# A generated convolution kernel, its projection and a small tower on eight cores: sums moved to GpSimd, weighted inputs to PSUM, residuals gathered by TensorE

### Which function is being tuned?

```python
# x: 32 sequences x 128 channels x 64 complex coefficients
V = exp(dtA[:, :, None] * arange(1024))
h = 2 * einsum('chn,hnl->chl', C * B * (exp(dtA) - 1) / A, V).real     # per sequence 128 x 1024
y = layernorm(h) @ Win.T + bin                                         # 128 x 128 per sequence: the stream
for l in range(4):                                                     # the tower
    y = y + sconv(silu(layernorm(y))) * scl                            # a scan along the 128 rows
    y = y + silu(layernorm(y) @ W1.T + b1) @ W2.T + b2                 # 512 hidden columns
h = h + layernorm(y) @ Wout.T + bout
h = h + base_and_top2_lora(layernorm(h))                               # 1024 x 1024, 8 experts of rank 16
```

### What was edited?

- `weighted`: the two weighted inputs are written to PSUM banks 3 and 4 and read from there by the first two products of every batch; the write waits for the third group of ScalarE's trigonometry, which uses these banks.
- The sum of each batch but the last is made by GpSimd, after all four products; the last stays on VectorE.
- Squares of blocks 0 and 1 are halved from eight chunks to four by VectorE (after batches 6 and 10); TensorE adds them up later.
- Projections share banks 2 and 7; the last batch is evicted straight into the block, and ScalarE copies it to `kt` afterwards.
- A block's residual is one VectorE instruction on 128 partitions, and TensorE puts the 32-row pieces in the streams' banks (`placed`), behind `late_means(1)`. VectorE no longer writes pieces in the first slots.
- In the tower the hidden pieces take four banks, ScalarE waits for one piece and not for two, and three of the four outer products stand ahead of the scan's product, where two stood.

```diff
-JOINED = 4
+JOINED = 5
+WEIGHTED = 3
 WMEAN, WCEN, FRAC = 1, 1, 3
 FAR_PARTS = (slice(0, 8), slice(8, 15))
-PROJECTED = (4, 5, 3, 7)
-SQUARES = ((2, 0), (2, P), (2, 2 * P), (1, 0))
+PROJECTED = ((2, 0), (2, 129), (2, 258), (7, 0))
+SQUARES = ((2, 388), (2, 389), (2, 390), (1, 0))
 STREAM = (2, 3, 6, 7)
 HIDDEN = (4, 5)
 STATISTICS = (slice(0, 3), slice(3, 4))
-FOLDED = 3
+CHUNKS = (4, 4, 8, 1)
...
-def hidden_at(f):
-    return HIDDEN[f // 2], f % 2 * P
+def hidden_at(k, f):
+    return ((1, P), (4, 0), (5, 0), (0, P))[f] if k < NL * C - 1 else (HIDDEN[f // 2], f % 2 * P)
...
+        def weighted(part):
+            return psum[:, WEIGHTED + part, :].rearrange("p (h c) -> p h c", c=C)
...
-                yield tt(dst.rearrange("p h (a c) -> p h a c", c=C), xw[:, part, t, :].unsqueeze(2).broadcast_to(wide_x),
+                yield tt(dst.rearrange("p h (a c) -> p h a c", c=C), weighted(part)[:, t, :].unsqueeze(2).broadcast_to(wide_x),
...
+            for i in range(BATCHES - 1):
+                pool.wait_ge(s_dq, 4 * (i + 1))
+                tt(much_d[:, 0, i % DB], much_d[:, 0, i % DB], much_d[:, 1, i % DB], ALU.add).then_inc(s_dvm, 1)
...
-                a(in_block(kblk, s), kt[:, :, :, h0:h0 + GH], ACT.Copy).then_inc(s_kb, 1)
-                if s < BATCHES - 1:
+                    a(kt[:, :, :, h0:h0 + GH], in_block(kblk, s), ACT.Copy).then_inc(s_kb, 1)
+                else:
+                    a(in_block(kblk, s), kt[:, :, :, h0:h0 + GH], ACT.Copy).then_inc(s_kb, 1)
                     a(in_block(ksq, s), kt[:, :, :, h0:h0 + GH], ACT.Square).then_inc(s_sq, 1)
...
-                        bank, at = hidden_at(f)
-                        act.wait_ge(t_w1, FC * k + f // 2 * 2 + 2)
+                        bank, at = hidden_at(k, f)
+                        act.wait_ge(t_w1, FC * k + (f + 1 if k < NL * C - 1 else f // 2 * 2 + 2))
...
-            tt(xw[:, 0], xw[:, 0], xt[:, 0], ALU.add)
-            tt(xw[:, 1], xw[:, 1], xt[:, 1], ALU.subtract).then_inc(s_xw, 1)
+            dve.wait_ge(s_trig, 3)
+            tt(weighted(0), xw[:, 0], xt[:, 0], ALU.add)
+            tt(weighted(1), xw[:, 1], xt[:, 1], ALU.subtract).then_inc(s_xw, 1)
...
-                dve.wait_ge(s_dq, 4 * (i + 1))
-                tt(much_d[:, 0, u], much_d[:, 0, u], much_d[:, 1, u], ALU.add).then_inc(s_dvm, 1)
+                if i == BATCHES - 1:
+                    dve.wait_ge(s_dq, 4 * (i + 1))
+                if i == BATCHES - 1:
+                    tt(much_d[:, 0, u], much_d[:, 0, u], much_d[:, 1, u], ALU.add).then_inc(s_dvl, 1)
...
-            def block_residual(b, sequences):
-                for c in sequences:
-                    p = slice(c * BLOCK, (c + 1) * BLOCK)
-                    ins = stt(res[b * BLOCK:(b + 1) * BLOCK, c, :], psum[p, PROJECTED[b], 0:D], rsk[p, 3, b:b + 1],
-                              binb[p, :], ALU.mult, ALU.add)
-                ins.then_inc(s_res, 1)
+            def block_residual(b):
+                bank, at = PROJECTED[b]
+                stt(res[:, b, :], psum[:, bank, at:at + D], rsk[:, 3, b:b + 1], binb[:], ALU.mult,
+                    ALU.add).then_inc(s_res, 1)
...
-                while n:
+                while n >= CHUNKS[b]:
...
+                if i in (6, 10):
+                    fold_squares(i // PER_BLOCK - 1)
...
-                for b, c in PIECES_IN.get(t, ()):
-                    block_residual(b, [c])
...
-                    block_residual(NB - 1, [t + 1])
...
-                pe.wait_ge(s_kb, 4 * (b + 1))
+                bank, at = PROJECTED[b]
+                if b < NB - 1:
+                    pe.wait_ge(s_kb, 4 * (b + 1))
+                else:
+                    pe.wait_ge(s_kb, 4 * (b + 1) - 1)
+                    pe.wait_ge(s_ev, BATCHES)
+                    pe.wait_ge(s_evd, 1)
...
-                if s in (5, 9, 13):
-                    squares(s // PER_BLOCK - 1)
+                if s in (7, 11, 13):
+                    squares({7: 0, 11: 1, 13: 2}[s])
             pe.wait_ge(s_ev, BATCHES - 1)
             late_means(0)
             project(NB - 1)
             squares(NB - 1)
+            def placed(c, blocks):
+                for b in blocks:
+                    ins = mm(psum[b * BLOCK:(b + 1) * BLOCK, STREAM[c], 0:D], ident[:, c * BLOCK:(c + 1) * BLOCK],
+                             res[:, b], start=True, stop=(b == NB - 1), skip_group_check=True)
+                if NB - 1 in blocks:
+                    ins.then_inc(s_placed, 1)
             late_means(1)
+            pe.wait_ge(s_kve, 1)
+            pe.wait_ge(s_res, NB - 1)
+            placed(0, range(NB - 1))
+            pe.wait_ge(s_res, NB)
+            placed(0, [NB - 1])
+            for c in range(1, C):
+                placed(c, range(NB))
...
-                        wait(pe, t_hid, FC * (k - 1) + f + 2 if k else 0)
+                    bank, at = hidden_at(k, f)
+                    if bank == 0:
+                        pe.wait_ge(t_s[0], min(t, NL * C))
...
-                    outer(last, (0, 1))
+                    outer(last, (0, 1, 2))
...
-                    if lay == 0:
-                        pe.wait_ge(s_res, FREED[c])
-                        wait(pe, w_sums, 2 if STREAM[c] == LATE_BANK else 0)
-                        mm(psum[:, STREAM[c], 0:D], ident[:], res[:, c], start=True, stop=False, skip_group_check=True)
...
-                    outer(last, (2, 3))
+                    outer(last, (3,))
```

More of the change, by code:

```diff
@@ L40 @@
 SCALING = 32 / RK
[L41 to L44, removed]
+LATE_BANK = 5
 LATE_CHUNKS = (1, 4, 6, A)
@@ L265, in build_program @@
                                     "numer", "quot", "one", "weight", "xt", "xw"))
-        s_dq, s_dvm, s_kp, s_ev, s_evd = (sem("g_" + n) for n in ("dq", "dvm", "kp", "ev", "evd"))
-        s_wmean, s_wneg, s_wcen, s_winc, s_kb, s_sq, s_proj, s_fold, s_stat, s_cm, s_m2, s_kve, s_krs, s_res = (
-            sem("p_" + n) for n in ("wmean", "wneg", "wcen", "winc", "kb", "sq", "proj", "fold", "stat", "cm", "m2", "ve", "rs", "res"))
+        s_dq, s_dvm, s_dvl, s_kp, s_ev, s_evd = (sem("g_" + n) for n in ("dq", "dvm", "dvl", "kp", "ev", "evd"))
+        s_wmean, s_wneg, s_wcen, s_winc, s_kb, s_sq, s_proj, s_fold, s_stat, s_cm, s_m2, s_kve, s_krs, s_res, s_placed = (
+            sem("p_" + n) for n in ("wmean", "wneg", "wcen", "winc", "kb", "sq", "proj", "fold", "stat", "cm", "m2", "ve", "rs", "res", "placed"))
         s_tab, s_tanh = sem("t_tab"), sem("t_tanh")
@@ L325, in evicted, with evicted_last @@
                     at.rearrange("p (h a b c) -> p h a b c", h=n, a=A, b=2)[:, :, :, half])
+        def evicted_last(half, heads, bank):
+            _, src = evicted(BATCHES - 1, half, heads, bank)
+            dst = in_block(kblk, BATCHES - 1)[half * FINE:(half + 1) * FINE, :, :, heads]
+            return dst.rearrange("p a c h -> p h a c"), src
         def in_block(tile, s):
@@ L467, in slot @@
             def slot(t, stage):
-                if t == LAST_PAIR0 + 1:
-                    front_rstd(0)
                 k = stage[1]
@@ L479, in slot @@
                     tt(rs[:, t % 2, w], ve[:, t % 2, w], powers[:, 0, w], ALU.pow).then_inc(t_rs, 1)
+                if t == LAST_PAIR0 + 1:
+                    front_rstd(0)
                 if t < 3:
@@ L617, in _ @@
                 for half in range(2):
-                    dst, src = evicted(s, half) if s < BATCHES - 1 else evicted(s, half, UPPER)
+                    dst, src = evicted(s, half) if s < BATCHES - 1 else evicted_last(half, UPPER, ROTATED[s % 4])
                     ins = a(dst, src, ACT.Copy)
@@ L888, in block_variances @@
                 dve.wait_ge(s_stat, b.stop)
-                for k in range(b.start, b.stop):
-                    ins = ts(rsk[:, 0, k:k + 1], psum[:, PROJECTED[k], D:D + 1], 1.0, None, ALU.mult)
-                ins.then_inc(s_cm, 1)
+                n = b.stop - b.start
+                bank, at = PROJECTED[b.start]
+                ts(rsk[:, 0, b], psum[:, bank, at + D:at + D + (n - 1) * (D + 1) + 1:D + 1], 1.0, None,
+                   ALU.mult).then_inc(s_cm, 1)
                 dve.wait_ge(s_cm, i + 1)
@@ L895, in block_variances @@
                 bank, at = SQUARES[b.start]
-                n = b.stop - b.start
-                stt(rsk[:, 2, b], psum[:, bank, at:at + n * P:P], EPS, rsk[:, 1, b], ALU.add,
+                stt(rsk[:, 2, b], psum[:, bank, at:at + n], EPS, rsk[:, 1, b], ALU.add,
                     ALU.subtract).then_inc(s_kve, 1)
-            def block_residual(b, sequences):
-                for c in sequences:
-                    p = slice(c * BLOCK, (c + 1) * BLOCK)
-                    ins = stt(res[b * BLOCK:(b + 1) * BLOCK, c, :], psum[p, PROJECTED[b], 0:D], rsk[p, 3, b:b + 1],
-                              binb[p, :], ALU.mult, ALU.add)
-                ins.then_inc(s_res, 1)
+            def block_residual(b):
+                bank, at = PROJECTED[b]
```

(69 more changed lines are left out.)

### What did one profiled run look like?

One profiled execution on the slowest core, in us unless ns is written; L12 is line 12 of the kernel. 1 busy time (PEld: TensorE's weight loads), 2 busy tenths in 40 slices (PEclk: granted clock), 3 DMA queues, 4 the chain that ended last, 5 costly groups with the idle time before them and its releaser, 6 DMA issues.

```text
span 234.4 us, 4455 instructions; the slowest of 8 cores (233.1 to 234.4 us)
## 1 busy us (share of the span) xinstructions
PE 206.2 (88%) x1566; PEld 177.6 (76%) x1566; DVE 195.8 (84%) x515; ACT 133.7 (57%) x342; POOL 77.2 (33%) x123
## 2 busy tenths in 40 slices
PE   0559995998989899779999999989899999999991
PEld 0534575988989897348888888878799999899890
DVE  4999999999999997898898898863979795776851
ACT  5989997897483847357788878754250210301000
POOL 7850000000000001354878788779140120310400
PEclk9999999799999999999999999999999999999997
DMA  4999991000000000000000000000000300202002
GB/s 105 294 309 335 287 366 43 0 3 0 3 3 0 3 1 4 1 0 0 0 3 1 3 1 0 3 1 0 0 3 0 89 3 0 89 4 89 0 0 89
DMA packets 5861, 12.53 MB, mean 53 GB/s; under 512 B 592, under 2 KB 3536, under 8 KB 5328
## 3 DMA queue, kind: packets, MB, share of 16 engines
q1 hardware_dynamic: 5840, 12.26, 16.9%
HBM read 10.16 MB, written 2.10 MB: 52 GB/s over the span
## 4 chain that ended last, share of the span: by engine, by line
PE 58%; DVE 24%; ACT 5%; DMA 4%; issue 4%; SPq 1%; POOL 1%; POOLq 0%; DVEq 0%; ACTq 0%
PE psum L1386 7%; PE psum L1388 7%; PE psum L1387 7%; PE psum L1179 5%; PE psum L1247 4%; DMA wraw<-wcat_t 4%; PE psum L1248 4%; PE psum L1317 3%; DVE scan_c L997 3%; DVE much_d L312 3%; DVE fine_d L315 3%; PE psum L1343 3%; ACT act_s L681 3%; PE psum L1263 3%; DVE scan_s L1001 2%
## 5 line engine op out<-in xcount | busy, mean ns | idle before, releaser
L1247 PE MATMUL psum<-much_d,fine_d 128*64 128x64 f32 x256 | 32.3, 229 | 2.7 <-DVE much_d L883 2.7
L1386 PE MATMUL psum<-wbh,xh 128*128 128x324 f32 (+1 forms) x96 | 33.4, 348 | 0.9 <-DVE xl L1080 0.9
L1388 PE MATMUL psum<-wbh,xl 128*128 128x324 f32 (+1 forms) x96 | 32.5, 338 | 0.0
L1387 PE MATMUL psum<-wbl,xh 128*128 128x324 f32 (+1 forms) x96 | 32.5, 338 | 0.0
L1248 PE MATMUL psum<-much_d,fine_d 128*64 128x64 f32 x256 | 31.6, 226 | 0.0
L1247 PEld LDWEIGHTS psum<-much_d,fine_d 128*64 128x64 f32 x256 | 26.0, 142 | 4.2 <-DVE much_d L883 3.5
L435 POOL TENSOR_TENSOR rsk<-rsk,powers 128x3 f32<-128x3 f32 (+1 forms) x2 | 1.4, 716 | 79.0 <-DVE rsk L897 79.0
L619 ACT ACTIVATE kt<-psum 64x256 f32<-64x256 f32 (+1 forms) x32 | 18.9, 592 | 14.5 <-PE psum L1248 14.3
L1248 PEld LDWEIGHTS psum<-much_d,fine_d 128*64 128x64 f32 x256 | 26.0, 143 | 0.0
L461 POOL TENSOR_TENSOR wbl<-wraw,wbh 128x580 fp32r<-128x580 f32 x16 | 22.6, 1416 | 5.2 <-DVE scan_s L1009 4.7
L1317 PE MATMUL psum<-w,hid 128*128 128x128 f32 x128 | 21.3, 291 | 0.5 <-ACT hid L661 0.5
(11 more groups left out here) (248 smaller groups left out, 506.8 us busy)
## 6 DMA issues: line engine op xcount, KB each, us to landing
wraw<-wcat_t SPq DMA_DIRECT2D x4, 1160.0 KB, 15.2
w<-w_t SPq DMA_DIRECT2D x2, 1024.0 KB, 23.2
out<-h SPq DMA_DIRECT2D x8, 162.0 KB, 4.2
out<-h SPq DMA_DIRECT2D x4, 188.0 KB, 2.8
winm<-win_t SPq DMA_DIRECT2D x1, 512.0 KB, 6.3
woraw<-wout_t SPq DMA_DIRECT2D x1, 512.0 KB, 13.0
lbraw<-lora_b SPq DMA_DIRECT2D x1, 512.0 KB, 13.3
bbase<-bbase_in SPq DMA_DIRECT2D x1, 512.0 KB, 14.5
```

Source lines behind the costliest of these rows:

```text
L1247: mm(o, fine_d[:, s % DB, 0, h], much, start=True, stop=False)
L1386: mm(dst, xh[:, u, k, :], wbh[:, k, o:o + n], start=(k == 0), stop=False)
L1387: mm(dst, xh[:, u, k, :], wbl[:, k, o:o + n], start=False, stop=False)
L1388: return mm(dst, xl[:, u, k, :], wbh[:, k, o:o + n], start=False, stop=(bank == 4 and k == A - 1))
```

### How fast was the old version?

| What | Value |
|---|---|
| median time of 3 runs | 235.85 us (235.81 to 236.12) |
| the profiled execution's own time | 236.22 us |
| its span (slowest core) | 234.4 us; cores 233.1 to 234.4 us |
| granted TensorE clock, cores | 0.977 to 0.991 |
| TensorE / VectorE / ScalarE / GpSimd busy, of the span | 88% / 84% / 57% / 33% |
| first product of batch 0, end of the last sum | 37.74 us, 87.96 us |
| first and last matmul of the batches (`L1247`, `L1248`) | 41.07 us, about 90.4 us |
| 70 to 90 us: TensorE / VectorE / ScalarE / GpSimd busy | 19.29 / 18.70 / 11.16 / 0.88 us |
| two batches of matmuls back to back (from 86.49 us) | 3.75 us |
| matmuls of one projection (`L1263`); of one block's squares, eight chunks (`L1275`) | 2.05 us; 0.95 us |
| three late column means on TensorE, from 94.00 us (`L1179`) | 2.82 us |
| first transpose of the tower; one slot in its middle | 98.40 us; 3.44 us |

### Faster or slower?

New time over old: 0.9775, so faster.

The kernel after took 230.74 us (median of 4 runs, 230.09 to 231.01), beside 235.94 us (median of 4 runs) for the kernel before: a ratio of 0.9775, 95% interval 0.9753 to 0.9797. That is 5.2 us less and lies inside the forecast range. The profiled execution took 230.09 us with a span of 228.3 us, 6.1 us under the span before. The total came out as forecast; its parts did not.

A forecast was written before the change was run, and what follows sets the result against it. The prediction took VectorE to set the generation's pace, with TensorE close behind. From 235.85 us it took 5.0 (generation), added 1.0 (tail) and took 1.7 (tower): about 230.2 us, range 227.6 to 233.2 us.

The forecast's parts named there:

- the tower: Tower steps: one outer product of about 0.22 us leaves the scan-to-transpose chain, 0.12 us in about 14 slots, 1.7 us less.
- the generation: Batch generation: VectorE sets the pace; its end was to move from 90.4 us to 84 to 85.5 us, 5 us less.
- the tail: After the batches: earlier last projection, but placing behind 2.8 us of column means and sixteen added matmuls; 1 us more.
- VectorE and GpSimd: Generation batches: the 0.6 us sum moves to GpSimd, a batch takes about 2.6 us, sixteen plus two halvings 43 us.
- The shelter: Next batch's first two products, reading PSUM, do not wait for GpSimd: 1.4 us of cover for 1.25 us of sum.
- TensorE's end: End of generation: TensorE needs 41 us from about 42.9 us, so it and VectorE end near 84 to 85.5 us.
- The squares of a block: TensorE's work in the generation: squares were priced at 0.95 us, beside 2.05 us for a projection.

### Why was the prediction right in total and wrong in its parts?

**The main cause.** The largest single cause of the 5.2 us is that GpSimd makes the batches' sums: with every sum put back on VectorE the kernel took 234.59 us, 3.9 us more than the 230.74 us of the changed kernel. The second is the tower: with the outer products split two and two again it took 233.36 us, 2.6 us more. In the profile, the generation as a whole ended only 2.0 us earlier (TensorE's last batch product at 88.45 us and not 90.44 us), because the change also starts it 1.1 us later, adds two halvings to VectorE and runs into TensorE's own work; the tower from its first transpose to its last scan is 3.8 us shorter. Forecast were 5.0 us from the generation, 1.0 us given back in the tail and 1.7 us from the tower: 230.2 us. That the total came so near is luck: the generation gave 3 us less than forecast, and the tower and the end of the kernel gave about as much more than forecast.

**VectorE and GpSimd: right.** A batch without its sum was forecast at 2.6 us, GpSimd's sum at 1.25 us, sheltered by the two products that read PSUM, and a start 1.1 us later. Measured: 2.4 to 2.5 us where VectorE does not wait, 1.27 us, a wait of 1.25 us before the write, and VectorE's last sum ends 5.2 us earlier (82.76 us, not 87.96). The shelter was forecast at 1.4 us and is 1.2 us, so the sum reaches a little into the next product and makes that pair 1.38 us long. That PSUM is what shelters it was tried: with the weighted inputs in SBUF each pair of products took 2.35 us in place of 1.28 and the kernel 240.39 us. The Trainium skill ("SBUF — State Buffer", Who interferes with whom) states that a VectorE instruction with two SBUF inputs contends with a GpSimd instruction that reads SBUF, and one with at most one SBUF input, outside the 2-port modes, does not. The trace agrees on both: 2.35 us with two SBUF inputs, 1.28 us with one.

**TensorE's end: the step that failed.** The prediction had TensorE need 41 us and end near 84 to 85.5 us. It started as forecast, but it needed 45.7 us (42.76 to 88.45). What the 41 us were added up from was not said. At the prediction's prices, sixteen batches of 1.875 us, three projections of 2.05 us and sixteen square products at an eighth of 0.95 us, with the four joining products at 48.56 us (1.9 us) and the 1.3 us that the half clock cost the kernel before, make 41.2 us; this is an estimate. Three things were longer.

- The squares of a block were taken as 0.95 us. That was half: eight products of one column take 1.87 us from the first to the next instruction behind them. It was so before the change too. Of the two rows of the kernel before below, the first is from a view that begins ahead of them; the second is from one that begins in their midst, and holds six of their sixteen instructions.

```profile
84.62 1.95 PE L1275 MATMUL psum<-over_l,ksq 128*128 128x1 f32 x16
...
85.75 0.81 PE L1275 MATMUL psum<-over_l,ksq 128*128 128x1 f32 x6
```

Sixteen such products stand ahead of the last batch product, so 1.8 us were left out. With 13 of the products left out of the kernel (3.1 us at 0.24 us each) it took 228.14 us, 2.6 us less, though VectorE's sums ended no earlier.

- In the kernel after the first operands come at 42.76 us in place of 41.07 us, TensorE stands idle before them (37.2 to 39.7 and 41.3 to 42.8 us), and its granted clock is 0.50 until 47 us, that is 1.2 and not 2.4 GHz: batch 0 and the first four products of batch 1 run at 0.213 us for a product in place of 0.117. In the kernel before it was thirteen products, not twenty, so this is 0.6 us more. With 18 added products filling the idle time the clock stayed at 1.00 and the kernel took 229.19 us, 1.55 us less.
- Ahead of the first projection TensorE waits 0.96 us for ScalarE's copy, where it did not wait before. No run took this wait away.

```profile
57.24 2.02 PE L1282 MATMUL psum<-winm,kblk 128*128 128x129 f32 x16 [0.96 <-ACT kblk L625]
```

The three come to 3.4 us of the 4.5 us by which the estimate is short; where the rest lies stays open.

**The tail: wrong in its net.** It was to cost 1.0 us. To the first transpose it did cost 0.7 us (8.68 us from the last batch product, before 7.96 us), since the placing stands behind 2.8 us of column means; the sixteen placing products themselves took only 1.08 us together. But from the scan of step 0 to that of step 3, where VectorE no longer writes piecewise residuals, the kernel gained 1.3 us. The outer products are only a small part of this: with them split two and two again the same three steps took 9.92 us, with the full change 9.72 us, before it 11.04 us. That the missing residuals made the rest is read from the traces; no run undid them alone.

**The tower: right mechanism, too small.** One outer product was to leave the chain between scan and transpose; forecast were 0.12 us in each slot, since ScalarE would shelter part of the outer product's 0.22 us. Measured: a slot went from 3.44 to 3.23 us, 0.21 us, about the whole outer product. With the outer products split two and two again, the slot was 3.44 us and the chain went through the scans as before. With the hidden pieces back in two banks, the slot was 3.34 us and the kernel took 231.87 us: ScalarE then starts them 0.23 us later and the third outer product is late, which is worth about 0.1 us of the 0.21. The scans left the chain, which now goes through ScalarE's shift and the hidden layer.

**Not forecast.** From the last scan to the end the span is 1.0 us shorter. In lines that the diff above leaves out, the change moves the last layer norm's power and statistics to other places among GpSimd's and VectorE's work there, and the first transpose behind it comes 4.9 us after the last scan's start and not 6.0 us. This was read from the traces only; no run undid it.

### What carries over to other kernels?

- Taking work from the engine that sets the pace gains only until the next engine limits: before pricing the move, add up that engine's own work and waits over the whole stretch from the trace, counting every instruction of a group. Here 5.2 us on VectorE became 2.0 us at TensorE's end.
- Where VectorE works beside GpSimd, give it an operand in PSUM: it cost nothing here (680 ns a product, 684 ns before), and the same sharing with both operands in SBUF made the kernel 9.7 us slower.
- Look at what TensorE does in the microseconds before a tight stretch: filling idle gaps with throw-away products was worth 1.55 us.

### What did the runs show of the hardware?

- A product of one column costs as much as one of 128. The eight of a block's squares, with weights of 128x128, took 1.87 us, 0.234 us each; the four first hidden products of a slot, of 128 columns with weights of the same size, took 0.99 us from the first to the next instruction behind them, about 0.25 us each. The 64-column products of a batch, with weights of 128x64, took 0.117 us each. The number of columns of the moving operand did not set the price of the squares.
- Sixteen products into quarters of 32 partitions took 1.08 us, 0.068 us each; a product of the same 128 columns into 128 partitions takes 0.22 us in the tower's chain. The placing products differ in their weights too (128x32, not 128x128), and no run separates the two.
- The clock's return is not the same in each execution, nor on each core of one: with TensorE's instructions up to there unchanged, the mean granted clock from 46 to 48 us on the slowest core was 0.74 in the kernel after and 0.50 in the two runs with an altered tower, whose last batch product ended 0.6 to 0.9 us later; in the kernel after it was 0.50 on cores 0 and 3 and 0.83 on core 7. The Trainium skill ("TensorE: Matmul & The Clock Gate", What's actually happening) states that the gate knows two levels only, 1.2 and 2.4 GHz; the stretches at 0.50 and 1.00 agree, and the 0.74 is a mean over the change.
